# Two small moves at the start and one at the last block of a two-layer attention kernel

**Profiler page.** One profiled execution on the slowest core, in us unless ns is written; L12 is line 12 of the kernel. 1 busy time (PEld: TensorE's weight loads), 2 busy tenths in 40 slices (PEclk: granted clock), 3 DMA queues, 4 the chain that ended last, 5 costly groups with the idle time before them and its releaser, 6 DMA issues.

```text
span 254.9 us, 6641 instructions; the slowest of 8 cores (253.2 to 254.9 us)
## 1 busy us (share of the span) xinstructions
PE 233.1 (91%) x2573; PEld 156.0 (61%) x2573; DVE 168.9 (66%) x434; ACT 133.4 (52%) x219; POOL 79.0 (31%) x104
## 2 busy tenths in 40 slices
PE   0899999999899999888898989999999999899985
PEld 0798488888758586434454545665555555566553
DVE  1651240788717999756899799979889879232235
ACT  2685130032583566633636443676676675458750
POOL 4002000000015184983999632471221212112210
PEclk9999999999999999999999799999999999999999
DMA  6999970000000625801732532300000000000002
GB/s 155 264 335 271 293 284 13 21 0 3 1 0 0 182 78 134 227 3 39 191 85 69 146 105 20 89 3 3 3 3 3 3 3 3 1 3 1 4 3 82
DMA packets 21121, 19.89 MB, mean 78 GB/s; under 512 B 8034, under 2 KB 20066, under 8 KB 20962
## 3 DMA queue, kind: packets, MB, share of 16 engines
q1 hardware_dynamic: 21054, 19.45, 27.3%
q10 hardware_dynamic: 36, 0.00, 0.0%
HBM read 10.37 MB, written 0.52 MB: 43 GB/s over the span
## 4 chain that ended last, share of the span: by engine, by line
PE 57%; DVE 16%; POOL 10%; issue 8%; ACT 5%; DMA 2%; SPq 1%; POOLq 0%; DVEq 0%; ACTq 0%
PE ps L954 11%; PE ps L1090 10%; PE ps L1106 9%; PE ps L1034 7%; PE ps L1116 5%; DVE pm L783 5%; PE ps L936 3%; PE ps L1169 3%; PE ps L1130 3%; POOL region_p L424 2%; POOL region_p L405 2%; POOL region_p L415 2%; POOL hml L434 2%; DMA x<-in_x 2%; ACT hml L533 2%
## 5 line engine op out<-in xcount | busy, mean ns | idle before, releaser
L652 ACT ACTIVATE region_p<-ps 128x1024 f32<-128x1024 f32 (+3 forms) x96 | 69.2, 772 | 43.9 <-PE ps L1090 43.8
L783 DVE TENSOR_REDUCE pm<-ps 128x1 f32<-128x512 f32 (+3 forms) x128 | 76.2, 634 | 13.7 <-PE ps L1034 8.3
L1034 PE MATMUL ps<-region_k,qst 96*32 96x512 bf16 (+3 forms) x640 | 49.2, 355 | 5.7 <-DVE pm L783 4.2
L452 POOL TENSOR_TENSOR region_p<-region_p,seen 128x128 int32<-128x128 int32 x64 | 28.6, 457 | 74.7 <-ACT region_p L652 74.7
L1106 PE MATMUL ps<-region_p,vu 128*17 128x256 f32 (+7 forms) x768 | 39.0, 322 | 0.5 <-ACT region_p L652 0.4
L1090 PE MATMUL ps<-qst,region_k 98*128 98x256 bf16 (+7 forms) x384 | 38.9, 244 | 0.6 <-ACT region_p L652 0.4
L1090 PEld LDWEIGHTS ps<-qst,region_k 98*128 98x128 bf16 x384 | 30.0, 98 | 12.6 <-ACT region_p L652 4.9
L1106 PEld LDWEIGHTS ps<-region_p,vu 128*17 128x17 f32 x768 | 20.1, 97 | 16.6 <-ACT region_p L652 1.8
L1034 PEld LDWEIGHTS ps<-region_k,qst 96*32 96x32 bf16 x640 | 14.2, 95 | 23.7 <-DVE pm L783 11.8
L405 POOL TENSOR_TENSOR region_p<-region_p,region_r 128x1024 f32<-128x1024 f32 x4 | 9.5, 2370 | 43.8 <-ACT region_p L517 43.8
L954 PE MATMUL ps<-wqkvo,region_t 128*128 128x256 f32 x80 | 20.2, 391 | 0.5 <-DVE region_t L808 0.4
(11 more groups left out here) (129 smaller groups left out, 286.8 us busy)
## 6 DMA issues: line engine op xcount, KB each, us to landing
region_k<-hml SPq DMA_DIRECT2D x24, 256.0 KB, 3.2
region_r<-in_rope SPq DMA_DIRECT2D x1, 2048.0 KB, 15.5
x<-in_x SPq DMA_DIRECT2D x3, 512.0 KB, 9.7
qst<-hml SPq DMA_DIRECT2D x24, 64.0 KB, 2.8
region_k<-in_wvT_a SPq DMA_DIRECT2D x1, 1024.0 KB, 14.9
region_k<-in_wkT_a SPq DMA_DIRECT2D x1, 1024.0 KB, 16.5
region_k<-in_woT_a SPq DMA_DIRECT2D x1, 1024.0 KB, 19.7
region_k<-in_wq_a SPq DMA_DIRECT2D x4, 256.0 KB, 8.8
```

The costliest lines, as they stand in the source:

```text
L452: pool.tensor_tensor(tile, tile, seen[:, :].unsqueeze(1).to_broadcast([P, HG, OT]), ALU.mult).then_inc(hid_ok, 1)
L652: act.activation(prob[:, s % SLOTS_P, :, off:], ps[:, bank:bank + 2, :].rearrange("p b (h t) -> p (b h) t", t=QB)[:, :, off:], ACT.Exp, sc ...
L783: dve.tensor_reduce(to, bank[:, 0:keys], AX.X, ALU.max).then_inc(mx_done, 1)
L1034: last = pe.matmul(ps[h * COLS:(h + 1) * COLS, bank, 0:keys], qst[0:KROWS, u * HG + h, (j * GT + a) * OT:(j * GT + a + 1) * OT], kst[0:KRO ...
```

**Timings so far.**

| | us |
|---|---|
| median of 3 runs (lowest, highest) | 257.64 (255.98, 257.67) |
| the profiled execution, its own time | 256.83 |
| its span on the slowest core (core 1) | 254.9 |
| TensorE busy (share of the span) | 233.1 (91%) |
| VectorE busy | 168.9 (66%) |
| ScalarE busy | 133.4 (52%) |
| GpSimd busy | 79.0 (31%) |

**Computes.**

```
x = x + attn_a(layernorm(x))   # linear attention: (q (k^T v)) / 8, 16 heads of 64, no softmax
x = x + ffn(layernorm(x))      # x W^T + pooled(x) disha
x = x + attn_b(layernorm(x))   # causal softmax attention with rotary positions, 16 heads of 16
x = x + ffn(layernorm(x))      # the same weights
```

**Change tried.** The load of the first two tiles becomes two loads with a semaphore each; statistics, deviation, reciprocal and shift of the two are made one tile at a time. GpSimd adds the two chunks of the feed-forward weights into one (`w_sum`), and the means are one product instead of two that add up. In the last block `ctx`, `wo` and `turn` of the first half stand one step later, the first tile of `wo` two steps and that of `ffn` one step later.

```
-CLOSING = {("ctx", 0): -7, ("wo", 0): -4, ("turn", 0): -3, ("ffn", 0): 1, ("ctx", 1): 4, ("wo", 1): 6, ("turn", 1): 8}
-FIRST_TILE = {FIRST_STEP[-1] - 6: ("wo", 0), FIRST_STEP[-1] - 1: ("ffn", 0)}
+CLOSING = {("ctx", 0): -6, ("wo", 0): -3, ("turn", 0): -2, ("ffn", 0): 1, ("ctx", 1): 4, ("wo", 1): 6, ("turn", 1): 8}
+FIRST_TILE = {FIRST_STEP[-1] - 4: ("wo", 0), FIRST_STEP[-1]: ("ffn", 0)}
...
+    w_sum = region_t[:, KC * GTOK + P:KC * GTOK + P + D]
...
-        sp.dma_start(x[:, 0:2, :], x_dram[:, 0:2, :]).then_inc(x_first, 16)
+        for j in range(2):
+            sp.dma_start(x[:, j, :], x_dram[:, j, :]).then_inc(x_first[j], 16)
...
         pool.tensor_tensor(weff[:, :, :], weff[:, :, :], dsh, ALU.add).then_inc(weff_ok, 1)
+        pool.wait_ge(weff_ok, 1)
+        pool.tensor_tensor(w_sum, weff[:, 0, :], weff[:, 1, :], ALU.add).then_inc(wsum_ok, 1)
...
-        act.wait_ge(pair_var, 1)
-        act.activation(sd[:, e, 0:2], mv[:, e, 0:2, 1], ACT.Sqrt, bias=eps[:, 0:1]).then_inc(pair_sd, 1)
-        act.wait_ge(pair_nb, 1)
         for j in range(2):
+            act.wait_ge(pair_var, j + 1)
+            act.activation(sd[:, e, j:j + 1], mv[:, e, j:j + 1, 1], ACT.Sqrt, bias=eps[:, 0:1]).then_inc(pair_sd, 1)
+        for j in range(2):
+            act.wait_ge(pair_nb, j + 1)
             act.activation(xn1[:, 0, j, :], x[:, j, :], ACT.Identity,
                            bias=nb[:, e, j:j + 1], scale=rs[:, e, j:j + 1]).then_inc(xn_ok, 1)
...
         def first_pair():
             e = LN[1, 0]
-            dve.wait_ge(x_first, 16)
             for j in range(2):
+                dve.wait_ge(x_first[j], 16)
                 dve.bn_stats(st[:, e, j, :], x[:, j, :]).then_inc(stats, 1)
-            dve.wait_ge(stats, 2)
+                dve.wait_ge(stats, j + 1)
+                dve.bn_aggr(mv[:, e, j, :], st[:, e, j, :]).then_inc(pair_var, 1)
             for j in range(2):
-                last = dve.bn_aggr(mv[:, e, j, :], st[:, e, j, :])
-            last.then_inc(pair_var, 1)
-            dve.wait_ge(pair_sd, 1)
-            dve.reciprocal(rs[:, e, 0:2], sd[:, e, 0:2]).then_inc(pair_rs, 1)
-            dve.wait_ge(pair_rs, 1)
-            dve.scalar_tensor_tensor(nb[:, e, 0:2], mv[:, e, 0:2, 0], -1.0, rs[:, e, 0:2], ALU.mult, ALU.mult).then_inc(pair_nb, 1)
+                dve.wait_ge(pair_sd, j + 1)
+                dve.reciprocal(rs[:, e, j:j + 1], sd[:, e, j:j + 1]).then_inc(pair_rs, 1)
+                dve.wait_ge(pair_rs, j + 1)
+                dve.tensor_scalar(nb[:, e, j:j + 1], mv[:, e, j, 0:1], rs[:, e, j:j + 1], -1.0, ALU.mult, ALU.mult
+                                  ).then_inc(pair_nb, 1)
...
-        pe.wait_ge(weff_ok, 1)
+        pe.wait_ge(wsum_ok, 1)
         pe.wait_ge(const_ok, 4)
-        for c in range(KC):
-            last = pe.matmul(ps[:, KB, 0:D], mean_w, weff[:, c, :], start=(c == 0), stop=(c == KC - 1))
-        last.then_inc(mean_ok, 1)
+        pe.matmul(ps[:, KB, 0:D], mean_w, w_sum, start=True, stop=True).then_inc(mean_ok, 1)
```

More of the change, by code:

```diff
@@ L263, in core_program @@
     x_in = [sem(f"x_in{g}") for g in range(GROUPS)]
-    x_first = sem("x_first")
+    x_first = [sem(f"x_first{j}") for j in range(2)]
     wv_in, wk_in, wo_in, wq_in = (sem(n) for n in ("wv_in", "wk_in", "wo_in", "wq_in"))
@@ L268, in core_program @@
     hide_ok = sem("hide_ok")
+    wsum_ok = sem("wsum_ok")
     const_ok, ident_ok, weff_ok, mean_ok, weffc_ok = (sem(n) for n in ("const_ok", "ident_ok", "weff_ok", "mean_ok", "weffc_ok"))
```

**After the run.** New time over old: 0.9924, so faster.

The changed kernel takes 255.33 us (median of 21 runs, 253.11 to 257.1) beside 257.21 us for the kernel before in the same series (21 runs). The ratio is 0.9924, with a 95% interval from 0.9901 to 0.9946: 1.95 us less, between 1.4 and 2.5. It leaves out executions in which the cores ran in a slower state, up to 290.25 us before.

A forecast was written before the change was run, and what follows sets the result against it. The prediction took TensorE, busy for 91% of the span, to bound the kernel. It summed 0.5 (start) + 0.43 (means) + 1.1 (last block) = 2.0 us, from 257.64 to 255.6 us, between 254.3 and 256.9.

The forecast's parts named there:

- The last block: Last block: TensorE's idle 0.83 and 0.36 us for VectorE mostly filled by ready scores or weighted products, about 1.1 us gained.
- The means: Product for the means: 0.86 us for four instructions on the chain; two remain, so 0.43 us go.
- The start: Kernel start: one statistic and one aggregate follow the second landing, first deviation moves ahead; 0.5 us taken as gain.
- one reason as a possibility: First group of products, at half pace: if that pace ended at a fixed time, only half the start's gain would stay.
- The forecast's way to a slower time: Last block: moved products delay scores and exponentials by more than the waits removed, loads land no earlier; about 258.4 us.

**Why the prediction was right in its time, and not in all its terms.**

The forecast was 255.6 us, a gain of 2.0 us made of three terms; measured were 255.33 us and a ratio of 0.9924. **The cause of the outcome:** in the last block TensorE waits 0.34 us for VectorE around the first half's closing in place of 1.34, which is 0.93 us (37.51 to 36.58 us from the last transpose of maxima to the end; 0.94 us with that move alone). The single product for the means is 0.43 us, a delay of ScalarE that the longer instruction stream took off the path 0.35 us, and the earlier start about 0.3 us. That is 2.0 us too, but not the 2.0 us of the forecast: the last block's term was too large, the start's probably was, and a gain that nobody foresaw made up for them. That the time came out so close is luck.

- **The last block, filling two waits of TensorE for VectorE, forecast 1.1 us, measured 0.93.** The mechanism held: scores and weighted products that were ready filled the waits of 0.83 and 0.36 us, and nothing was given back at the end. The size was off because the next wait grew: the transposes of the result now wait 0.34 us for VectorE's sum, 0.15 before. All 8 cores show the same waits, within 0.01 us.
- **The means, one product for two, forecast 0.43 us, measured 0.43:** two product instructions on the chain for four, and GpSimd's sum was there in time (done at 23.2 us, needed at 30.2, core 1).
- **The start, two loads and statistics tile by tile, forecast 0.5 us: the least certain term, and about 0.3 us by what was measured.** The first products did move, from 6.38 us (mean of the four kernels with the old start: the one before, and those with only the means, only the last block or only ScalarE's stream changed) to 5.78 (the changed kernel and that with the start changed alone), more than expected, although the second of two loads lands later than one load of both (4.31 us for 3.82 with only the load split).

  But only a part is left at the product with M, 36 us on: with 0.43 us added where the means are one product, the kernels with the old start have 42.61 us there in the mean and those with the new one 42.31. That is 0.3 us, with a standard error of 0.16. The timed runs fit: with the start changed alone, the cores with a granted clock of 0.998 or more were 0.64 us faster, of which 0.35 is ScalarE's delay. So 0.5 us is not excluded, but 0.3 is nearer. Over the 64 cores of all profiled kernels (eight) the product with M comes 0.23 us earlier for each microsecond that the first products come earlier, with a standard error of 0.15. With the two tiles in two loads and no other change, the first products came 0.47 us later and the product with M no later.

  The forecast named one reason as a possibility and did not count it: the first group runs at half pace, and an earlier start meets more of it. From the first product to the transposes behind the group it took 4.76 us with the old start (32 cores) and 4.97 with the new (16 cores). Chain of waits of the changed kernel, core 1:

```profile
6.01 5.46 PE ps L1122 x16
...
12.71 2.62 PE ps L1122 x16
```

and core 2, which began 0.46 us later and had the second group 0.72 us earlier:

```profile
6.47 4.64 PE ps L1122 x16
...
11.99 2.62 PE ps L1122 x16
```

  Where the start is early, the data behind is not always there. The timeline of TensorE on core 6 of the changed kernel has a wait of 1.12 us for the second group of x; in the kernel before, the longest such wait was 0.65 us, on core 3. Core 7 has one for the query weights, which no core of the kernels with the old start has (core 0 has another, 0.48 us):

```profile
12.83 2.88 PE L1122 MATMUL ps<-region_k 128*128 128x256 f32 x16 [1.12 <-ACT region_k L554]
```

```profile
34.13 7.17 PE L1173 MATMUL ps<-region_k 128*128 128x256 f32 x32 [0.58 <-DMA region_k<-in_wq_a]
```

  All such waits make 0.27 us for each core in the two kernels with the new start, and 0.15 in the four with the old one. So of the lost 0.3 us about 0.2 went to the pace and 0.1 to the waits; the standard error of each is about 0.1 us, so the division is rough.
- **What the forecast lacked: 0.35 us from ScalarE.** With one tiny square root and two met waits put at the head of ScalarE's stream of the old kernel, and nothing else, the stretch between the product with M and the first scores fell from 80.99 to 80.69 us; with the changed kernel it is 80.64, and with the means or the last block changed alone it stays at 81.00 and 80.97. The change lengthens that stream in its new start, by one activation and two waits as well, and so pays off at 67 us, in work that it does not touch. The profile before shows 0.37 us of "issue" there, but not what ends it. What ScalarE stands still for is not shown.
- **The forecast's way to a slower time**, that the moved products hold up the scores of the last block and the loads land no earlier, did not come: from the last transpose of maxima to the end each core took 36.43 to 36.79 us, for 37.35 to 37.74 before, and the first tile landed 0.76 us earlier.

**What to carry to other kernels.**

Idle time of the busiest engine that a row puts down to another engine, late in the kernel and behind no further load, was here gain that reached the end: put work that is already ready into it, and check which wait comes next. An earlier start is worth only what is left of it at the next point that all cores pass; here a slow first pace and loads still under way took about half. For terms under half a microsecond compare stretches over all cores and not the spans of the slowest, and change one part at a time, since a sum that comes out right may be right by two errors.

**What the runs showed of the hardware.**

- ScalarE has a delay of 0.33 us, the same on all 8 cores, at a place that depends on how many instructions stand ahead in its stream; one instruction and two waits more move it off the path. The Trainium skill, "Runtime: NRT & Kernel Launch", section "Instruction fetch mechanics", says that engines get their instructions in blocks of 256 and that crossing a block's edge is mostly hidden. These runs agree that a place in the stream can cost something, 0.33 us on the critical path here. The traces also place a fetch of instructions near it: a packet of 8 KB on the instruction queue q14 starts 0.64 to 0.94 us after the delayed copy begins on all 32 cores of the four kernels with the delay, and 0.08 to 0.40 us before that copy on all 32 of the four without. So the fetch moves with the delay, which fits such an edge; no run here shows the edge to be the cause.
- The granted clock reads 1.00 over the first 40 us, the upper of its two levels (1.2 and 2.4 GHz), yet the first group of products runs at half pace: 16 product instructions in 5.35 us and then in 2.62, on core 1 of the kernel before. Here the pace at the start had to be read from the durations.
- Two loads of one tile each put the first tile there at about 3.06 us, 0.76 earlier than one load of both, and the second at 4.31, 0.49 later (means over the cores). With statistics of the two tiles made as a pair that delays the first products by 0.47 us, tile by tile arithmetic on one load brings them 0.30 us earlier, and both together 0.60.
